# A causal attention stage with fp32 split in two parts: 64-column value strips, two score banks and two projection banks

**Profiler page.** The page is one execution under the profiler, slowest core; times in us unless marked ns, Lnnn a source line. Parts: engine busy times, 40 slices in busy tenths (PEclk is TensorE's granted clock), DMA queues, the critical chain, the costliest instruction groups (busy, mean ns, idle before and its releaser), DMA issues.

```text
span 1652.5 us, 26201 instructions
## 1 busy us (share of the span) xinstructions
PE 1505.2 (91%) x9492; PEld 1318.1 (80%) x9492; DVE 956.0 (58%) x1299; ACT 767.9 (46%) x1300; POOL 321.1 (19%) x341
## 2 busy tenths in 40 slices
PE   4789899799999999999999588996989999999986
PEld 4667699699999999999999476774778878878875
DVE  6677455457666666666665455632655555555562
ACT  3366445344434444444443445451665454464452
POOL 7605311375334451010000211201000000000000
PEclk9979899899999999999999799998999989999999
DMA  6835389575767666666563434433443443443421
GB/s 211 244 87 167 111 276 327 181 264 197 237 221 244 228 206 219 212 228 206 200 218 126 135 134 177 178 128 102 128 139 89 130 130 94 133 135 90 132 64 39
DMA packets 169012, 279.58 MB, mean 169 GB/s; under 512 B 10737, under 2 KB 94193, under 8 KB 166898
## 3 DMA queue, kind: packets, MB, share of 16 engines
q1 hardware_dynamic: 153954, 235.19, 44.3%
q0 software_dynamic: 9552, 33.04, 5.9%
q10 hardware_dynamic: 5440, 10.49, 1.6%
HBM read 218.38 MB, written 60.29 MB: 169 GB/s over the span
## 4 chain that ended last, share of the span: by engine, by line
PE 65%; DVE 12%; ACT 9%; DMA 8%; issue 5%; SPq 1%; POOL 0%; ACTq 0%; DVEq 0%; POOLq 0%
PE up L1442 24%; PE y_ps L1459 12%; PE pj_l L1993 10%; PE o_ps_l L2045 4%; ACT p_l L2113 3%; DMA x<-r_d 3%; PE t_ps_l L2029 2%; PE mlp_ps L1753 2%; DVE w_lo L1371 2%; ACT pt_hi_l L2121 2%; DVE pt_lo_l L2209 2%; PE hid_ps L1737 2%; PE pj_l L989 2%; DMA w_raw<-in_L_ffn_w 1%; ACT w_hi L1315 1%
## 5 line engine op out<-in xcount | busy, mean ns | idle before, releaser
L1442 PE MATMUL up<-xs_hi,w_hi 128*128 128x256 f32 x1280 | 359.6, 281 | 7.8 <-DVE w_lo L1371 5.1
L1442 PE MATMUL up<-xs_lo,w_hi 128*128 128x256 f32 x1280 | 358.6, 280 | 0.0
L1442 PE MATMUL up<-xs_hi,w_lo 128*128 128x256 f32 x1280 | 358.3, 280 | 0.0
L1371 DVE TENSOR_TENSOR w_lo<-w_raw,w_hi 128x3072 fp32r<-128x3072 f32 x80 | 271.7, 3396 | 116.7 <-ACT w_hi L1315 115.8
L1442 PEld LDWEIGHTS up<-xs_hi,w_hi 128*128 128x128 f32 x1280 | 242.1, 189 | 14.8 <-DVE w_lo L1371 7.9
L1442 PEld LDWEIGHTS up<-xs_lo,w_hi 128*128 128x128 f32 x1280 | 241.9, 189 | 2.8
L1442 PEld LDWEIGHTS up<-xs_hi,w_lo 128*128 128x128 f32 x1280 | 242.0, 189 | 0.0
L1315 ACT CAST w_hi<-w_raw 128x3072 fp32r<-128x3072 f32 x80 | 221.6, 2770 | 24.7 <-ACT y_rows L1346 12.9
L2113 ACT ACTIVATE p_l<-s_ps_l,nmax_l 128x512 f32<-128x512 f32 (+3 forms) x256 | 131.4, 525 | 143.7 <-DVE nmax_l L2201 143.7
L2209 DVE TENSOR_TENSOR pt_lo_l<-t_ps_l,pt_hi_l 128x1280 fp32r<-128x1280 f32 x64 | 95.5, 1492 | 129.4 <-ACT pt_hi_l L2121 129.4
L1336 ACT ACTIVATE silu<-up 128x512 f32<-128x512 f32 x80 | 48.0, 601 | 218.9 <-PE up L1442 218.9
(11 more groups left out here) (304 smaller groups left out, 3037.1 us busy)
## 6 DMA issues: line engine op xcount, KB each, us to landing
w_raw<-in_L_ffn_w SPq DMA_DIRECT2D x240, 512.0 KB, 5.2
q_stack_l<-q_moved_l SPq DMA_DIRECT2D x48, 256.0 KB, 4.5
k_stack_l<-k_moved_l SPq DMA_DIRECT2D x48, 256.0 KB, 4.2
y_d<-y_rows ACTq DMA_DIRECT2D x20, 512.0 KB, 3.4
q_moved_l<-q_hi_lo_l SPq DMA_DIRECT2D x16, 512.0 KB, 2.6
k_moved_l<-k_hi_lo_l SPq DMA_DIRECT2D x16, 512.0 KB, 3.3
xin<-in_L_attn_x SPq DMA_DIRECT2D x4, 1024.0 KB, 6.5
xn_d<-xin SPq DMA_DIRECT2D x4, 1024.0 KB, 4.7
```

The source lines that it names most:

```text
L1371: eng.tensor_tensor(wlo[s][:], raw[:, r, :], whi[s][:].bitcast(F32), ALU.subtract).then_inc(wlo_done, 1)
L1442: last = eng.matmul(up_ps[q][n][:, j * SLOTS:(j + 1) * SLOTS], w[s][:, at], v[:, k, :], start=(step == 0), stop=(step == 3 * KC - 1))
```

**Timings so far.**

| what | value |
|---|---|
| time, median of 3 runs | 1659.49 us (1659.31 to 1660.24) |
| span of the profiled execution | 1652.5 us |
| TensorE busy, whole span | 1505.2 us (91%) |
| VectorE, ScalarE busy, whole span | 956.0 us (58%), 767.9 us (46%) |
| score matmuls of the second attention, first and last start | 1152.5 us, 1615.4 us |
| TensorE busy from 1153 to 1630 us | 442.18 of 477 us, granted clock 0.98 |
| VectorE, ScalarE busy in that stretch | 270.17 us, 254.60 us |

**Reference program.**

```python
def _L1_attn_ref(x, w_qkv, w_out):
    HIDDEN, HEADS, HEAD_DIM = 512, 16, 32
    qkv = (x @ w_qkv).reshape(b, s, 3, HEADS, HEAD_DIM)
    q, k, v = (qkv[:, :, 0], qkv[:, :, 1], qkv[:, :, 2])
    q = q / scale
    scores = jnp.einsum('bqhd,bkhd->bhqk', q, k)
    scores = jnp.where(causal_mask[None, None], scores, NEG)
    attn = jax.nn.softmax(scores, axis=-1)
    out = jnp.einsum('bhqk,bkhd->bqhd', attn, v).reshape(b, s, HIDDEN)
    return out @ w_out
...
x = L0_attn_x
xn = _layernorm(x, axis=-1)
x = x + _L0_attn_ref(xn, ...) + _L0_ffn_ref(xn, ...)
xn = _layernorm(x, axis=-1)
x = x + _L1_attn_ref(xn, ...) + _L1_ffn_ref(xn, ...)
```

**Modification.** The generic attention function is replaced by one for the second attention. It differs in these points:

- The value strip holds high and low half side by side, 64 columns a head, two heads wide. A value matmul gives 32 rows of v_hi and 32 of v_lo at once, so there are two a tile instead of three. The output bank holds a pair of heads instead of four, and is copied out for each pair.
- `rows` becomes four matmuls of 64 columns with `fold`, two stacked identities, which turn the rows and add the two halves; it runs once a pair.
- The scores use two banks: tile 3 in one, tiles 2 and 0 together in the other, tile 1 in the first again. The mask of tiles 2 and 0 is one matmul.
- The transposes of a head are copied in two parts (512 and 768 columns), and each has its own semaphore steps.
- Jobs use two banks of `pj` and stand in slots A to D of a step. The q and k jobs stand in slot C, behind the values. ScalarE and VectorE serve them in the next step, behind the work on that step's first scores.

The constants `fold` and a doubled mask are kept for the whole kernel. The loops over bodies are unrolled.

```diff
-        pj = ps(st, n_("pj"), [P, SEQ])
+        strip = sb(st, "v2_strip", [P, 2, RT, 2, 192], F32R)
+        s_ps = ps(st, "s_ps_l1", [P, 2, SEQ])
+        pj = ps(st, "pj_l1", [P, 2, SEQ])
...
+        LEAD = [("q", 0, 0), ("k", 0, 0)] + [("v", 0, t) for t in range(RT)]
+        for g in range(GROUPS):
+            if g:
+                SLOT[(4 * g - 4, "C")] = ("q", g, 0)
+                SLOT[(4 * g - 3, "C")] = ("k", g, 0)
+            SLOT[(4 * g + 4, "B")] = ("rows", 2 * g, 0)
+            SLOT[(4 * g + 6, "B")] = ("rows", 2 * g + 1, 0)
+            SLOT[(4 * g + 7, "A")] = ("back", g, 0)
+        for b in range(BATCH):
+            end_ = 16 * b + 19
+            last_ = b == BATCH - 1
+            for t, at in enumerate(((end_, "C"), (end_ + 1, "A"), (end_ + 1, "C") if last_ else (end_ + 2, "A"),
+                                    (end_ + 2, "A") if last_ else (end_ + 3, "A"))):
+                SLOT[at] = ("out", b, t)
+            if b:
+                for t, at in enumerate(((-4, "A"), (-3, "A"), (-2, "C"), (-1, "A"))):
+                    spot = (16 * b + at[0], at[1])
+                    SLOT[spot if spot not in SLOT else (spot[0], "D")] = ("v", b, t)
...
+        def act(eng):
...
+            for s in range(LAST):
...
+                    exponent(s, 3)
+                    exponent(s, 2)
+                    exponent(s, 0)
+                job_at(s - 1, "C")
+                job_at(s, "A")
+                if 0 <= s - 1 < NH:
+                    t_hi(s - 1, 0)
+                if s < NH:
+                    exponent(s, 1)
+                if 0 <= s - 1 < NH:
+                    t_hi(s - 1, 1)
...
+        def dve(eng):
...
+            for s in range(LAST):
+                if s < NH:
+                    maximum(s, 3)
+                    maximum(s, 2)
+                    maximum(s, 0)
+                job_at(s - 1, "C")
+                job_at(s - 1, "D")
+                if 0 <= s - 2 < NH:
+                    t_lo(s - 2, 1)
+                job_at(s, "A")
+                if s < NH:
+                    maximum(s, 1)
+                if 0 <= s - 1 < NH:
+                    t_lo(s - 1, 0)
+                job_at(s, "B")
...
+        def pe(eng):
...
+                        for i in range(RT):
+                            last = eng.matmul(o[:, i * 64:(i + 1) * 64], oraw[:, i * P:(i + 1) * P], fold[:], start=True, stop=True)
...
+                for k in ks:
+                    c = slice(T_AT[k], T_AT[k] + T_WIDTH[k])
+                    for part in (pth, ptl):
+                        last = eng.matmul(o_ps[:, k * P:SEQ], strip[:, g % 2, k, pair, 64 * jj:64 * jj + P], part[:, m % 2, c],
+                                          start=(jj == 0 and k == 0 and part is pth), stop=(jj == 1 and k == 2 and part is ptl))
...
+            for s in range(LAST):
...
+                    scores(s, (3,))
+                    scores(s, (2, 0))
+                job_at(s, "A")
+                m = s - 1
+                if 0 <= m < NH:
+                    eng.wait_ge(exp_done, RT * m + RT)
+                    if m:
+                        eng.wait_ge(tl_done, 2 * m - 1)
+                    transposes(m, (0,))
+                job_at(s, "B")
+                m = s - 2
...
+                    eng.wait_ge(tl_done, 2 * m + 1)
+                    values(m, (0,))
+                if s < NH:
+                    scores(s, (1,))
+                m = s - 1
+                if 0 <= m < NH:
+                    if m:
+                        eng.wait_ge(tl_done, 2 * m)
+                    transposes(m, (1, 3, 2))
+                m = s - 2
+                if 0 <= m < NH:
+                    eng.wait_ge(tl_done, 2 * m + 2)
+                    values(m, (1, 3, 2)).then_inc(pv_done, 1)
+                job_at(s, "C")
+                job_at(s, "D")
```

More of the change, by code:

```diff
@@ L968, in pe @@
         def pe(eng):
[L969 removed]
+            eng.wait_ge(const_done, 12)
             def x_transposed(b):
@@ L1026, in scores @@
                            start=True, stop=False)
-                eng.matmul(o[:, i * P:(i + 1) * P], ident_b[:], mask_b[:], start=False, stop=True).then_inc(s_done, 1)
+                eng.matmul(o[:, i * P:(i + 1) * P], ident_b[:], mask_b[:, 0], start=False, stop=True).then_inc(s_done, 1)
             def transposes(m, ks):
@@ L1768, in mlp_stage @@
         return dict(sp=sp, pool=pool, act=act, dve=dve, pe=pe)
[L1772 to L1785, removed]
-        st = ExitStack()
[L1787 to L1827, removed]
-        pj = ps(st, n_("pj"), [P, SEQ])
-        st.close()
[L1830 to L1872, removed]
-        number = {}
[L1875 to L1912, removed]
-        def last_out(g):
-            before = ("out", g // per_batch * per_batch - 1, RT - 1)
-            return number.get(before)
-        def slots_of(s):
-            n = len(jobs(s))
-            return {0: (), 1: (1,), 2: (0, 1), 3: (0, 1, 3)}.get(n, (0, 1, 2) + (3,) * n)
-        def lead(s):
-            return sum(slot_ == 0 for slot_ in slots_of(s))
-        def pe_jobs(eng, todo, at):
-            for job in todo:
-                what, g, t = job
-                u = number[job]
-                b = g // per_batch
-                if u:
-                    eng.wait_ge(pj_free, at.jobs(u))
-                if what in ("q", "qA") and g % per_batch == 0:
-                    eng.wait_ge(xt_in[b % XB], at.batches(32 * (b // XB + 1), 32 // XB))
-                x_h, x_l = xth[:, b % XB], xtl[:, b % XB]
-                if what == "sign":
-                    m, n = divmod(g, HM)
-                    eng.wait_ge(sign_step, 3 * SLABS * (m + 1))
-                    for c in range(KC):
-                        last = eng.transpose(pj[:].bitcast(BF16)[:, c * P:(c + 1) * P], sign_block(g, c), ident_b[:])
-                    last.then_inc(pj_done, 1)
-                    continue
-                if what == "table":
-                    eng.wait_ge(table_in, 16)
-                    eng.transpose(pj[:, 0:SC], table[:], ident[0:SC, 0:SC]).then_inc(pj_done, 1)
-                    continue
@@ L1950, in pe_jobs @@
                 if what in ("rows", "back"):
                     if what == "rows":
-                        eng.wait_ge(oraw_done, at.groups(g + 1))
-                    else:
-                        eng.wait_ge(pj_free, at.jobs(number[("rows", g, 0)] + 1))
-                    for i in range(RT):
-                        src = oraw[:, i * P:(i + 1) * P] if what == "rows" else on[:, i, :]
-                        last = eng.transpose(pj[:, i * P:(i + 1) * P], src, ident[:])
+                        eng.wait_ge(oraw_done, g + 1)
@@ L1958, in pe_jobs @@
+                        for i in range(RT):
+                            last = eng.matmul(o[:, i * 64:(i + 1) * 64], oraw[:, i * P:(i + 1) * P], fold[:], start=True, stop=True)
+                    else:
+                        freed(eng, ("rows", 2 * g, 0))
+                        freed(eng, ("rows", 2 * g + 1, 0))
+                        for i in range(RT):
+                            last = eng.transpose(o[:, i * P:(i + 1) * P], on[:, i, :], ident[:])
                     last.then_inc(pj_done, 1)
-                    continue
+                    return
@@ L1960, in pe_jobs @@
                 if what == "out":
-                    eng.wait_ge(pj_free, at.jobs(number[("back", g, 0)] + 1))
+                    freed(eng, ("back", PER * g + PER - 1, 0))
                     c = slice(t * P, (t + 1) * P)
-                    terms = [(a[:, k, c], w_[:, k, :]) for k in range(per_batch)
+                    terms = [(a[:, k, c], w_[:, k, :]) for k in range(PER)
                              for a, w_ in ((oth, W["o_hi"]), (oth, W["o_lo"]), (otl, W["o_hi"]))]
-                    if rotated:
-                        terms += [(W["ones_r"][:, 0:P], W["bo_hi"][:]), (W["ones_r"][:, 0:P], W["bo_lo"][:])]
@@ L1967, in pe_jobs @@
-                    o = pj[:]
-                elif what == "v" and rotated:
-                    for i in range(RT):
-                        c = slice(i * P, (i + 1) * P)
-                        terms = [(a[:, k, c], w_[:, k, :]) for k in range(KC)
-                                 for a, w_ in ((x_h, W["v_hi"]), (x_h, W["v_lo"]), (x_l, W["v_hi"]))]
-                        terms += [(W["ones_r"][:, 0:P], W["bv_hi"][:]), (W["ones_r"][:, 0:P], W["bv_lo"][:])]
-                        for n, (a, b_) in enumerate(terms):
-                            last = eng.matmul(pj[:, c], a, b_, start=(n == 0), stop=(n == len(terms) - 1))
-                    last.then_inc(pj_done, 1)
-                    continue
-                elif what == "v":
-                    c = slice(t * P, (t + 1) * P)
-                    terms = [(a[:, k, c], w_[:, k, :]) for k in range(KC)
-                             for a, w_ in ((x_h, W["v_hi"]), (x_h, W["v_lo"]), (x_l, W["v_hi"]))]
-                    o = pj[:]
-                else:
```

(208 more changed lines are left out.)

406 lines of the change are left out of this document (236 added, 170 removed).

**After the run.** Slower: a run takes 3.7% more time than it did.

| | before | changed |
|---|---|---|
| time, median of 4 runs each | 1659.87 us (1659.31 to 1660.71) | 1718.76 us (1716.30 to 1729.72) |
| ratio, 95% interval | | 1.0367 (1.0322 to 1.0412) |
| span of the profiled execution | 1652.5 us | 1717.2 us |
| second attention, first projection to the end | 525.5 us | 584.2 us |
| of it: to the first scores / first to last head's scores / from there to the end | 25.6 / 461.9 / 37.9 us | 23.0 / 527.4 / 33.9 us |

The change made the kernel 3.7% slower, 58.9 us by the medians. The stage that was rewritten accounts for 58.7 us in the two profiled executions; the other 6 us between the spans lie ahead of it (its first projection starts at 1133.0 instead of 1127.0 us). That start moves from execution to execution: in the kernels of the experiments, which are alike up to there, it lies between 1130.9 and 1141.1 us.

A forecast was written before the change was run, and what follows sets the result against it. TensorE was taken as the limit for most second-attention heads, with an order of waits added. Cut, folds and waits gave 473 us for 463; less 8 for lead and tail, +2 us: 1662 us, range 1636 to 1684.

The forecast's parts named there:

- The wait behind a q or k job: Second attention, step after a q or k job: transposes start 5.2 us after the scores, not 2.8.
- The steps of a group: Second attention, four heads with q and k jobs: 7.0 + 9.4 + 6.7 + 4.3 = 27.4 us, against about 23.5.
- The comparison with the kernel before: Second attention: a batch takes 124 us for 116; with first and last batches shorter, 473 us for 463.
- The gain of the cut: Second attention, TensorE: one value matmul in three removed saves 39.7 us; folds of rows add at most 19 us.
- Lead and tail: Second attention's lead and tail: the second projection bank and a shorter first step save 8 us.
- The other side: Second attention: q and k halves finish early enough to stay off TensorE's path; full 40 us less folds, near 1630 us.

**Why the prediction was wrong.**

The kernel took 1718.8 us where 1662 with a range of 1636 to 1684 was forecast. The direction and the main wait were right, the size was not: +2 us forecast, +58.9 measured. The direction was hardly more than a toss, with 0.48 for slower and 0.38 for faster.

**Main cause of the outcome.** The rewritten stage serves the q and k projections too late. ScalarE and VectorE split them into halves behind the next head's three exponentials, ahead of the low half of the transposes that TensorE waits for; and the stacks that the next heads need are stored and reloaded only when the split is done. TensorE idles 83.6 us between the first and the last head's scores, where it idled 29.5, and its granted clock falls from 0.98 to 0.91. With the same instructions and only the order on ScalarE and VectorE changed, so that the job is served first in the step, the kernel took 1665.6 us, a ratio of 1.0026 (1.0001 to 1.0050) to the kernel before instead of 1.0367. With the same instructions, but the job run inside TensorE's wait and served in the same step, it took 1659.5 us, ratio 0.9986 (0.9965 to 1.0007). So the order of the same instructions makes the whole slowdown. Why the best order gains nothing is a second question, and it was not tested.

**The wait behind a q or k job: right.** In the step behind such a job the transposes were to start 5.2 us behind the scores. They start 5.1 us behind them, and TensorE waited 55.5 us in the stage for this low half, where it waited 16.2. With the low half put ahead of the job that wait was 5.8 us and the kernel took 1687.6 us.

**The steps of a group: undersized. This is the step that failed.** Four heads, the first with a q and the second with a k job, were forecast at 7.0 + 9.4 + 6.7 + 4.3 = 27.4 us. Heads 8 to 11 took 7.1 + 11.0 + 8.0 + 4.9 = 31.0 us, and the stretch from the first to the last head's scores 527 us where 473 were forecast. The 9.4 us were right where the clock held: of the 15 steps with a k job eight took 9.3 or 9.4 us, and six took 10.9 to 12.2 us, each with a projection of 3.6 to 4.3 us in it (the very first took 5.9).

The comparison with the kernel before failed too. A batch was forecast at 124 us "for 116", but 116 is that kernel's whole stretch divided by four. Its two middle batches took 126.1 and 122.4 us, the first and the last 109.1 and 104.3. So 124 us for a middle batch was no slowdown at all; the changed kernel's took 141.0 and 142.4 us. And the 8 us a batch make 32 us in all, not the 10 by which the stretch was to grow: the shorter first and last batches were taken off the new kernel only.

Three things were left out of the steps:

- *The clock.* Every matmul was priced as at full speed, 2.77 us for the 12 of a projection. Behind a wait of 2.5 us the 12 took 3.6 to 4.3 us in six of eight cases, behind the wait for x 4.6 to 5.0 us. Over the stretch the lower clock is worth about 32 us, by busy time times granted clock (443.8 us at 0.91 against the 412 us that the same work takes at 0.98). This is the largest term that the sum lacked: the 473 us forecast leave some 61 us of idle time beside those 412, and 83.6 were measured, 23 us more. The Trainium skill (TensorE: Matmul & The Clock Gate, "A second HAM failure mode: psum-queue depth-cycling") tells of a kernel that swings between the two clocks because TensorE idles often and briefly; the trace agrees, with a granted clock of 0.51, the level of 1.2 GHz, in the first half of a projection behind a wait of 2.5 us and 1.00, that of 2.4 GHz, in its second half.
- *The load of x.* The v job of the next batch stands three heads behind the last k, and the load of x is issued only behind that k's split, store and reload. It takes 8.9 us to land, and TensorE waits 3.9 us for it three times, 11.6 us in all, where it waited 1.8. Putting the load ahead of the k's store and reload did not help: the kernel took 1716.9 us, as the reload of k came late instead.
- *The stacks.* The late split also delays the next group's q and k, which are stored and reloaded as stacks. TensorE stood 6.2 us ahead of scores without a releaser in the profile. With only the low half put ahead of the job that was 16.1 us, and the last reload landed when the scores started. With the job served first it was 1.3 us.

**The gain of the cut: right per matmul, wrong as a term that adds.** One value matmul in three was to save 39.7 us, less at most 19 us for folding the rows. Busy time times clock fell by about 20 us in the stretch, and the third matmul put back raised it by 40 us, so the work is as sized. But put back, it cost the kernel only 18.7 us: half went into waits and into a higher clock. Even the best order gives no gain over the kernel before: its stretch has some 20 us less work (26 by its own rows, which are good to a few us), but 17 us more idle time, and its clock of 0.95 instead of 0.98 costs about 13 us.

**Lead and tail: about right.** Eight us less were forecast ahead of the first and behind the last head's scores; the stretch to the first scores fell by 2.6 us and that behind the last by 4.0. The lead ends on a reload of k (4.4 us of waiting), which two projection banks do not hasten.

**The other side.** The full 40 us less folds, near 1630 us, was named as the strongest way to be wrong. It did not come, not even with the job run in the wait and served in its own step: TensorE still waited 25.2 us for a score bank to be read, where the kernel before with its three banks waited 0.9, and 11.9 us for x, where that waited 1.8. The forecast has no term for the step from three score banks to two. That these two waits keep the best order from gaining is read from its trace; no kernel with three score banks, and none with this order and x in time, was run.

**What to carry to other kernels.**

Where a stage is a ring of short waits between three engines, price a new order per step, with what each engine has queued ahead of the piece that another waits for, and look at what each job releases later (a store, a reload, a bank), not only at its own cost. Serve what releases a transfer first: that order alone took the kernel from 1718.8 to 1665.6 us. Before adding a difference per batch to a total, check that both sides were averaged over the same batches. Work taken off TensorE is worth its time only where TensorE is what the step waits for, and a wait also costs what the slower clock adds to the matmuls behind it.

**What the runs showed of the hardware that was not expected.**

The granted clock fell behind waits of only 2.5 us, in six of eight cases, and in the kernel before behind waits of 1.3 to 1.4 us, in four of six: matmuls of 512 columns then started 0.43 us apart instead of 0.23. The length of the last wait alone did not decide it. A kernel with more work in the same places ran at a higher clock: with a third value matmul the mean granted clock of the stretch was 0.94, without it 0.91, and 40 us of work cost 18.7 us of time.
